# Prologue by order of arrival, dots ahead of need, and the final projections grouped by operand in an eight-core graph-attention kernel

## The edit

The order of work changes in the prologue and in the tail. The loads interleave v's blocks with the first x tile, and the first adjacency tile is issued earlier. `sum_v` runs as two halves around the first z2 tile, and two z2 tiles are cut in half around `spread_v` and `spread_l`. VectorE's splits and left dots are reordered. `right` runs up to six more dots ahead in the loop. The remainders of W_sa move behind the loop, and four gate dots into it. All z2 projections stand ahead of all z1 projections. The epilogue's own order of calls on VectorE stays.

```diff
-WARM = 8
+WARM = 10
-    FIRST_GATE = 2
+    FIRST_GATE = 5
     EARLY_DOTS = 4
-    TAKE_Z2 = TILES - KT
-    WEIGHT_STEPS = [5 + 2 * n for n in range(2 * KT)]
+    GATE_DOT_STEPS = [TILES - EARLY_DOTS + n for n in range(EARLY_DOTS)]
+    TAKE_Z2 = TILES - LEAD + 1
+    W_GCNB_STEPS = [7, 10, 13, 16]
+    W_SA_STEPS = [TILES - LEAD + k for k in range(KT)]
+    WEIGHT_STEPS = W_GCNB_STEPS + W_SA_STEPS
...
+    EXTRA_DOT_STEPS = [2, 5, 8, 12, 15, 18]
+    def dots_until(j):
+        return min(TILES, j + 3 + len([n for n in EXTRA_DOT_STEPS if n <= j]))
...
-            for k in range(KT):
-                sp.dma_start(w_t[:, k, :], w_sa_t[k]).then_inc(w_t_loaded[k], 16)
-            for n in range(CHUNKS + STAGES):
+            load_w_t(0)
+            load_w_t(1)
+            load(0)
+            load_w_t(2)
+            load_w_t(3)
+            for n in range(1, CHUNKS + STAGES):
                 load(n)
...
+            load_adj(0)
             nc.gpsimd.memset(ones[:, :], 1.0).then_inc(ones_ready, 1)
...
@@ TensorE
-            sum_v()
+            sum_v((0, 1))
             sum_z2(0)
+            sum_v((2, 3))
+            sum_z2(1, (0, 1))
             spread_v(1, v_l_bank, v_l_spread)
+            sum_z2(1, (2, 3))
             spread_v(0, v_r_bank, v_r_spread)
-            sum_z2(1)
             sum_z2(2)
+            sum_z2(3, (0, 1))
             spread_l()
-            for j in range(3, LEAD):
+            sum_z2(3, (2, 3))
+            for j in range(4, LEAD):
                 sum_z2(j)
...
             sum_rows()
+            pe.wait_ge(lo_ready, UNTIL_W_GCNB)
+            for c in range(CHUNKS - 1):
+                project(z2[c], z2_hi, z2_lo, 1, c, slice(0, D), p2_done)
+                if c == 1:
+                    turn_rows()
+
+            pe.wait_ge(gate_adds, 1)
+            pe.wait_ge(denoms_ready, 1)
+            project(z2[CHUNKS - 1], z2_hi, z2_lo, 1, CHUNKS - 1, slice(0, D), p2_done)
+            pe.wait_ge(z1_lo_ready, KT)
             pe.wait_ge(lo_ready, len(PIECES))
             for c in range(CHUNKS):
-                if c == CHUNKS - 1:
-
-                    pe.wait_ge(gate_adds, 1)
-                    pe.wait_ge(denoms_ready, 1)
-                project(z2[c], z2_hi, z2_lo, 1, c, slice(0, D), p2_done)
-                if c == 0:
-                    turn_rows()
-                    pe.wait_ge(z1_lo_ready, KT)
                 for n, cols in enumerate(pieces_of(c)):
@@ VectorE, prologue
+            split_w_t_lo(0)
+            split_w_t_lo(1)
+            split_lo(0)
+            split_w_t_lo(2)
+            split_w_t_lo(3)
...
-            split_lo(0)
             split_lo(1)
...
+            dve.wait_ge(v_l_spread, 1)
+            left(0)
+            left(1)
             split_lo(2)
-            dve.wait_ge(v_l_spread, 1)
-            for c in range(CHUNKS):
-                left(c)
+            left(2)
+            left(3)
...
             split_lo(4)
+            mask(0)
             split_lo(5)
-            mask(0)
+            weights_lo(0)
             right(1)
-            weights_lo(0)
             split_lo(6)
@@ VectorE, loop and tail
             for j in range(TILES):
                 mask(j + 1)
-                right(j + 2)
+                for n in range(dots_until(j - 1), dots_until(j)):
+                    right(n)
...
+                if j in GATE_DOT_STEPS:
+                    gate_dot(GATE_DOT_STEPS.index(j))
...
             for n in range(EARLY_DOTS, 2 * CHUNKS):
                 gate_dot(n)
+            for n in range(UNTIL_W_SA, UNTIL_W_SA + 2):
+                split_lo(n)
...
+            for n in range(UNTIL_W_SA + 2, len(PIECES)):
+                split_lo(n)
             dve.wait_ge(alpha_ready, 1)
```

More of the change, by code:

```diff
@@ L74, in adj_resnorm_kernel @@
             PIECES.append(("w", WEIGHT_STEPS.index(j)))
+    UNTIL_W_GCNB = PIECES.index(("w", KT - 1)) + 1
+    UNTIL_W_SA = len(PIECES) - KT
     def split_until(j):
         return min(TILES, j + 1 + SPLIT_AHEAD) + len([n for n in WEIGHT_STEPS if n <= j])
+    EXTRA_DOT_STEPS = [2, 5, 8, 12, 15, 18]
+    def dots_until(j):
+        return min(TILES, j + 3 + len([n for n in EXTRA_DOT_STEPS if n <= j]))
     def tile_split(i):
@@ L248, in load, with load_w_t @@
                 sp.dma_start(raw(n), source).then_inc(done, 16)
+            def load_w_t(k):
+                sp.dma_start(w_t[:, k, :], w_sa_t[k]).then_inc(w_t_loaded[k], 16)
             sp.dma_start(a_col[:, :, :], a_sa).then_inc(a_loaded, 16)
-            for k in range(KT):
-                sp.dma_start(w_t[:, k, :], w_sa_t[k]).then_inc(w_t_loaded[k], 16)
-            for n in range(CHUNKS + STAGES):
+            load_w_t(0)
[4 more added lines that the diff above has]
+            for n in range(1, CHUNKS + STAGES):
                 load(n)
@@ L285, in _ @@
                                     pattern=[[-1, P]], channel_multiplier=1).then_inc(ident_ready, 1)
+            for j in range(1, ADJ_RING):
+                load_adj(j)
             pool.wait_ge(ident_ready, 1)
+            nc.gpsimd.memset(esum[:, :], 0.0).then_inc(consts_ready, 1)
+            for n, value in enumerate((-0.5, 1.5, -1.0)):
+                nc.gpsimd.memset(factor[:, n:n + 1], value).then_inc(consts_ready, 1)
+            nc.gpsimd.memset(den_col[:, 0:ROWS - 1], 0.0).then_inc(den_col_ready, 1)
+            nc.gpsimd.memset(den_col[:, ROWS - 1:ROWS], 1.0).then_inc(den_col_ready, 1)
             nc.gpsimd.tensor_tensor(fold[0:ROWS, 0:2], ident[0:ROWS, 0:2], ident[0:ROWS, 2:4], ALU.add) \
@@ L290, in _ @@
                 .then_inc(fold_ready, 1)
[L291 to L296, removed]
+            for j in range(ADJ_RING, TILES):
                 load_adj(j)
@@ L370, in normalise, with split_w_t_hi @@
                     .then_inc(chunk_ready, 1)
-            for o in range(KT):
+            def split_w_t_hi(o):
                 act.wait_ge(w_t_loaded[o], 16)
                 nc.scalar.copy(w_t_hi[:, o, :], w_t[:, o, :]).then_inc(w_t_hi_ready, 1)
+            split_w_t_hi(0)
+            split_w_t_hi(1)
             split_hi(0)
+            split_w_t_hi(2)
+            split_w_t_hi(3)
             split_hi(1)
@@ L380, in _ @@
             split_hi(2)
-            split_hi(3)
             act.wait_ge(v_r_spread, 1)
             nc.scalar.copy(v_r[:, :], v_r_bank[:, :]).then_inc(v_r_ready, 1)
+            split_hi(3)
             split_hi(4)
@@ L437, in _, with sum_v @@
         def _(pe):
-            def sum_v():
+            def sum_v(blocks):
                 pe.wait_ge(a_spread, 2)
-                for o in range(KT):
+                for o in blocks:
                     block_o = slice(o * P, (o + 1) * P)
@@ L448, in sum_v @@
                                            stop=(o == KT - 1))
-                ins.then_inc(v_summed, 1)
+                if KT - 1 in blocks:
+                    ins.then_inc(v_summed, 1)
             def spread_v(h, into, done):
@@ L462, in spread_l, with sum_z2 @@
                     .then_inc(l_spread, 1)
-            def sum_z2(j):
+            def sum_z2(j, blocks=range(KT)):
                 pe.wait_ge(adj_loaded[j % ADJ_RING], 16 * (j // ADJ_RING + 1))
@@ L468, in sum_z2 @@
                 hi, lo = tile(j)
-                for k in range(KT):
+                for k in blocks:
                     d = slice(k * P, (k + 1) * P)
@@ L473, in sum_z2 @@
                                                start=(j == 0 and part is hi), stop=(j == LAST and part is lo))
-                ins.then_inc(z2_steps, 1)
+                if KT - 1 in blocks:
+                    ins.then_inc(z2_steps, 1)
             def sum_z1(j):
@@ L637, in _, with split_w_t_lo @@
             nc.vector.tensor_tensor(a_lo_halves, a_halves, a_hi_halves.bitcast(F32), ALU.subtract).then_inc(a_spread, 1)
-            for o in range(KT):
+            def split_w_t_lo(o):
                 dve.wait_ge(w_t_hi_ready, o + 1)
@@ L670, in _ @@
                 mask(j + 1)
-                right(j + 2)
+                for n in range(dots_until(j - 1), dots_until(j)):
+                    right(n)
                 weights_lo(j + 1)
-                for n in range(split_until(j - 1), split_until(j)):
+                for n in range(min(split_until(j - 1), UNTIL_W_SA), min(split_until(j), UNTIL_W_SA)):
                     split_lo(n)
+                if j in GATE_DOT_STEPS:
+                    gate_dot(GATE_DOT_STEPS.index(j))
                 if j == FIRST_GATE:
@@ L681, in _ @@
                     take_z2(j - TAKE_Z2)
-            for n in range(EARLY_DOTS):
-                gate_dot(n)
             dve.wait_ge(esum_hi_ready, 1)
```

## The computation

```python
ts = adj @ x                                      # 3327 nodes, 512 features
gate_a = sigmoid(concat([ts, x]) @ Wa.T + ba)     # gate_b likewise, with Wb, bb
h = x @ W_sa
scores = (h @ a_left)[:, None] + (h @ a_right)[None, :]
e = where(adj != 0, exp(-leaky_relu(scores, 0.01)), 0)
x_a = (e / (e.sum(1) + 1e-5)) @ h
x_b = adj @ (x @ W_gcnb) + b_gcnb
out = layernorm(x + sigmoid(gate_a * x_a + gate_b * x_b))
```

## Baseline

| what | value |
|---|---|
| time, median of 3 | 147.37 us (147.19 to 147.76) |
| the profiled execution | 148.74 us, span of its slowest core 146.9 us |
| spans of the cores | 144.6 to 146.9 us |
| busy in the span: TensorE, VectorE, ScalarE | 134.3, 114.9, 73.1 us |
| TensorE between 25 and 115 us | busy throughout, granted clock 1.00 |
| one z2 tile (8 matmuls), one z1 tile (12 matmuls) there | 1.5 us, 2.3 us |
| granted clock between 14.3 and 17.5 us | 0.50 |
| first matmul that reads an own x tile | at 13.54 us |
| `spread_l` on TensorE; first `l_row` copy on ScalarE | at 20.64; at 21.54 us |
| first remainder of e (`e_lo`) on VectorE | 24.24 to 24.89 us |
| first z1 matmul | at 25.88 us |
| last z1 tile ends, first projection starts | 115.0, 116.88 us |
| one projection of a chunk | 12 matmuls, 0.23 us apart |
| turn of the gate rows on TensorE (8 records) | 0.82 us, from 119.65 us |
| last projection of z2 ends | 137.3 us |
| final store issued, span ends | about 144.2, 146.9 us |

### One profiled run, no edit

How to read it: one execution, slowest core, us unless ns; L and a number is a source line. 1 busy time by engine, 2 the same in 40 slices (tenths; PEclk the granted TensorE clock), 3 DMA queues, 4 the chain that set the end, 5 groups by cost and what they waited for, 6 DMA issues and landing times.

```text
span 146.9 us, 2138 instructions; the slowest of 8 cores (144.6 to 146.9 us)
## 1 busy us (share of the span) xinstructions
PE 134.3 (91%) x680; PEld 123.3 (84%) x680; DVE 114.9 (78%) x249; ACT 73.1 (50%) x151; POOL 22.4 (15%) x66
## 2 busy tenths in 40 slices
PE   7853999999999999999999999999999999999910
PEld 7423899999999999999999999999999677777900
DVE  3343798999999999989899999996894585655773
ACT  3334547557666656565656566634450639131240
POOL 7940001111211111111000000000000000134160
PEclk9999599999999999999999999999999999999996
DMA  4989999687555445374823432000000000001103
GB/s 65 253 241 328 319 338 298 162 237 188 138 132 134 135 124 158 120 248 76 260 91 128 124 90 71 4 0 0 2 0 0 0 4 0 0 5 57 58 0 116
DMA packets 10820, 17.28 MB, mean 118 GB/s; under 512 B 1713, under 2 KB 5249, under 8 KB 10809
## 3 DMA queue, kind: packets, MB, share of 16 engines
q1 hardware_dynamic: 7065, 11.61, 28.0%
q0 software_dynamic: 3744, 5.54, 13.6%
HBM read 16.29 MB, written 0.85 MB: 117 GB/s over the span
## 4 chain that ended last, share of the span: by engine, by line
PE 84%; DMA 6%; DVE 2%; POOL 2%; SPq 1%; issue 1%; POOLq 0%; ACT 0%; DVEq 0%
PE bank L472 27%; PE bank L488 13%; PE bank L489 13%; PE bank L490 13%; DMA x_own<-x_dram 6%; PE bank L521 5%; PE bank L523 4%; PE bank L522 4%; POOL moment L315 2%; SPq L252 1%; PE bank L502 1%; PE bank L455 1%; PE bank L457 1%; PE bank L514 1%; DVE q L723 1%
## 5 line engine op out<-in xcount | busy, mean ns | idle before, releaser
L472 PE MATMUL bank<-adj,x_hi 128*128 128x416 f32 x104 | 37.4, 359 | 3.5 <-DVE x_lo L576 3.5
L472 PE MATMUL bank<-adj,x_lo 128*128 128x416 f32 x104 | 36.9, 355 | 0.0
L488 PE MATMUL bank<-e_hi,x_hi 128*128 128x416 f32 x104 | 36.4, 350 | 0.0
L489 PE MATMUL bank<-e_lo,x_hi 128*128 128x416 f32 x104 | 36.4, 350 | 0.0
L490 PE MATMUL bank<-e_hi,x_lo 128*128 128x416 f32 x104 | 36.4, 350 | 0.0
L349 ACT ACTIVATE e_hi<-u,c_col 128x416 fp32r<-128x416 f32 x26 | 16.7, 644 | 33.2 <-DVE u L601 29.2
L472 PEld LDWEIGHTS bank<-adj,x_hi 128*128 128x128 f32 x104 | 19.8, 191 | 4.3 <-issue 4.0
L279 POOL DMA_DIRECT2D adj<-adj_t_dram x26 | 13.9, 560 | 51.6 <-DVE u L601 39.5
L472 PEld LDWEIGHTS bank<-adj,x_lo 128*128 128x128 f32 x104 | 19.9, 192 | 0.5 <-issue 0.2
L490 PEld LDWEIGHTS bank<-e_hi,x_lo 128*128 128x128 f32 x104 | 19.5, 188 | 0.2
L489 PEld LDWEIGHTS bank<-e_lo,x_hi 128*128 128x128 f32 x104 | 19.5, 188 | 0.2
(11 more groups left out here) (105 smaller groups left out, 160.4 us busy)
## 6 DMA issues: line engine op xcount, KB each, us to landing
stage<-x_dram SPq DMA_DIRECT2D x22, 256.0 KB, 3.6
adj<-adj_t_dram POOLq DMA_DIRECT2D x26, 208.0 KB, 6.8
q<-w_sa_t_dram SPq DMA_DIRECT2D x4, 256.0 KB, 4.6
x_own<-x_dram SPq DMA_DIRECT2D x4, 256.0 KB, 10.2
stage<-w_gcnb_dram SPq DMA_DIRECT2D x4, 256.0 KB, 3.7
stage<-w_sa_dram SPq DMA_DIRECT2D x4, 256.0 KB, 2.9
out_dram<-y SPq DMA_DIRECT2D x3, 208.0 KB
w_row<-w_gate_row_dram SPq DMA_DIRECT2D x2, 256.0 KB, 15.3
```

Source lines behind the costliest of these rows:

```text
L472: ins = nc.tensor.matmul(z2[k][:, 0:OWN], part[:, d], adj[:, j % ADJ_RING, :], start=(j == 0 and part is hi), stop=(j == LAST and part is lo))
L488: nc.tensor.matmul(z1[k][:, 0:OWN], hi[:, d], e_hi[:, s, :], start=(j == 0), stop=False)
L489: nc.tensor.matmul(z1[k][:, 0:OWN], hi[:, d], e_lo[:, s, :], start=False, stop=False)
```

## Timing with the edit

The edit cost 5.8% of the run time.

The changed kernel took 156.0 us (median of 4 runs, 155.8 to 156.55), against 147.28 us (147.13 to 147.76) for the kernel before. The ratio is 1.058, 95% interval 1.054 to 1.063: 8.7 us slower. The profiled execution took 156.15 us, its slowest core (core 0) spans 154.4 us, and no core spans less than 151.5.

What follows compares the result with a forecast made beforehand. TensorE was taken to set the time until the projections, then VectorE's epilogue the end. 147.4 - 0.5 (prologue) - 0.2 (gaps) + 3.2 (tail) = 149.9 us; predicted 149.8 us, 8 times in 10 between 148.2 and 151.1.

Steps and rivals of the forecast that it cites:

- The tail: After the sums: VectorE's 3.8 us per chunk outlasts z1 projections every 2.76 us; last mix at 142.9 us, costing 3.2 us.
- 0.2 us of gaps: TensorE in the tail: the number of matmuls stays, and perhaps 0.2 us of gaps between them goes.
- I expect the dots to start no more than 0.8 us earlier.: VectorE's prologue: left dots, at 16.88 us before, gain at most 0.8 us, as second x tile and v's last block arrive late.
- TensorE will wait twice for about a microsecond: Prologue: tile 2's split between the dots and half of tile 3 ahead of `spread_l` cause two waits of about a microsecond.
- a gain of 0.5 us: Prologue in sum: first z1 matmul estimated at 25.4 us instead of 25.88.
- The loop stays full of matmuls, so dots ahead and late splits of W_sa bring nothing there.: Loop on TensorE: no gap until the projections, so these two reorderings were given no gain or cost.

## Looking back

### Why the prediction was wrong

The main cause of the loss is the order of the projections: with that alone the kernel before took 3.1% longer, and the stretch from its first projection to the end grew from 30.20 to 34.22 us. With all z1 projections at the end, VectorE's 3.7 us of epilogue per chunk no longer hide behind the 5.5 us that TensorE took for the two projections of a chunk; they outlast the 2.8 us of one. The second is the new order of loads and work ahead of the sums: with the new front alone, and the old tail, the kernel took 2.7% longer.

- **The tail, foreseen and too small.** The prediction said that with all z1 projections at the end, VectorE's 3.8 us of epilogue per chunk would outlast TensorE's 2.76 us, and cost 3.2 us, with 0.2 us of gaps won. The mechanism is shown: the mixes came 3.73 to 4.09 us apart without waiting for TensorE, and with 0.67 us per chunk hoisted into the wait ahead of them they came 3.20 us apart and the tail was 1.9 us shorter. The cost was 4.0 us, so this term was 0.8 us too small. The first mix came 15.1 us after the first projection, not 14.6; the first interval was 4.09 us, so the last chunk's mix began 4.3 us later than before, where 3.9 was predicted. What follows the last mix's second half took 7.2 us instead of 6.75, which the sum had as unchanged. The 0.2 us of gaps gave nothing, as VectorE sets the end.
- **"I expect the dots to start no more than 0.8 us earlier."** The bound held, but it was a bound on a gain, and the dots came 0.7 us later. One reason given, the second x tile, was right: it landed at 12.4 us in both kernels, and ScalarE takes up v only behind its split. The other, v's later last block, was seen but not priced. v's last matmul went from 10.0 to 14.1 us, and ScalarE took v up at 14.6 us instead of 13.0. With all of v ahead of the first z2 tile its last matmul still came at 12.7 us, as its last block landed at 11.2 us and not at 7.9; the other 1.4 us are the first z2 tile, which started at 10.0 instead of 12.4 us and in the slowest core ran at half clock until 13.3 us, while v's last blocks had been split by 11.5 us. With all of v first, the first left dot was later still, at 17.2 us, as 12 z2 matmuls then stood ahead of the spread.
- **"TensorE will wait twice for about a microsecond" was taken as a cost of those tiles, not of the chain.** This is the step that failed most. The prediction named both insertions, the split of tile 2 between the left dots and half of tile 3's z2 matmuls ahead of `spread_l`, and still summed the prologue to a gain of 0.5 us. The waits came (0.87 and 0.69 us). Their cost is on the path to the first weights: from the first left dot to the copy of `l_row`, the row of left dots as it comes back from TensorE, 6.2 us instead of 4.2. With both undone it was 4.20 us again and the first z1 matmul came 2.0 us sooner. The measured first z1 matmul was 2.5 us later than before, where 0.5 us earlier was predicted: 3.0 us off, 2.0 of them by the two insertions.
- **"The loop stays full of matmuls, so dots ahead and late splits of W_sa bring nothing there."** That holds for those two. What was missed is the swap of two VectorE instructions just ahead of the loop, the dot of tile 1 and the first remainder of e: the dot now comes second. ScalarE waited 2.0 us for that dot, the split of tile 6 and the second remainder of e followed late, and TensorE lost 0.95 us. With the dot moved back, the stretch took 88.92 us, as before.

By stretches: 2.5 + 0.95 + 4.0 = 7.5 us of the medians' 7.6 us in the spans, where the prediction had -0.5, 0 and +3.0. The slowest cores of the two profiled executions differ by 7.4 us, and so do their times (148.74 and 156.15 us); the difference of 8.7 us is between the medians, and the profiled execution of the kernel before was slower than each of its four timed runs. The direction was right, by the tail, whose mechanism was foreseen; the size was not, by the prologue and the loop, and the time of 156.0 us lay far above the range, which ended at 151.1 us.

### What to carry to other kernels

An idle gap on the busiest engine is worth filling only with work that ends before the chain that closes the gap is ready. Find first what that chain hangs on: here it was the second x tile, which landed at 12.4 us in both kernels. Then look at what the filler will stand in front of in program order, on each engine. When two engines alternate in a tail, each hiding behind the other, grouping the work of one by kind takes the cover from the other: compare the period of both per chunk before reordering, and move the follower's work along, as hoisting the gated steps here gave back 1.9 us. An instruction that another engine waits for goes ahead of those that only the own engine needs.

### What the runs showed of the hardware

The granted clock of TensorE fell in the prologue although no idle pause was longer than 1.3 us. In the windows of the changed kernel's slowest core (columns: window in us, its length, then busy us and instructions of TensorE, its weight loads, VectorE, ScalarE, GpSimd, then granted clock, DMA share, GB/s):

```profile
11.00:13.50 2.50, 2.50 (x9) 2.38 (x8) 1.57 (x4) 0.62 (x1) 0.00 (x0) 0.50 1.13 305
13.50:14.30 0.80, 0.80 (x4) 0.60 (x3) 0.00 (x0) 0.00 (x0) 0.00 (x0) 0.50 1.10 342
14.30:17.50 3.20, 3.04 (x10) 2.22 (x8) 0.69 (x1) 1.11 (x2) 0.00 (x0) 0.66 1.12 318
```

Matmuls of 416 columns were 0.35 us apart there and 0.19 us after 17 us, those of 512 columns 0.43 us apart: the lower level, 1.2 GHz. The granted clock was 0.50 from 9.7 to 16.5 us. It fell in the second of two pauses, of 1.3 and 1.2 us, that ended at 8.0 and 10.42 us, and from there on TensorE was busy nearly all the while.

The cores do not agree, and pauses alone do not tell them apart. In the kernel before, five cores had 3.4 us at the lower level in the prologue and three had none. One of those three is core 0, with pauses of 1.2 and 1.1 us, much as in the changed kernel. The slowest core, with a pause of 3.5 us, had 3.4 us of it. In the changed kernel, five cores had 3.4 us, two had 6.8 us and one, with pauses of 1.6 and 0.9 us, had none. So shorter pauses did not keep the clock up here; what decides it in a given core is not shown.

The Trainium skill, "TensorE: Matmul & The Clock Gate", section "Part 1: The HAM clock gate", says that "the default state is throttled, and activity releases the throttle". The trace agrees in that the clock rose again under matmuls without a pause. In the section "Wait — 56ns, not 53.3ns?" the same page says that matmuls start N / 1.2 GHz apart while the array is cold, 426.7 ns for 512 columns. The trace agrees with the spacing, 0.43 us.
